# Side work of two engines spread over the pair loop, a reordered DMA queue and one inverse root for the heads

### Which function is being tuned?

```python
# attention part, for 16 heads of 16
x_ln = layernorm(x);  q = x_ln;  k = v = ctx
ig, fg = cat(q, k, v) @ Wi + bi, cat(q, k, v) @ Wf + bf
log_f_cum = cumsum(log_sigmoid(fg))
log_D = tril(log_f_cum[s] - log_f_cum[t]) + ig[t]
max_log_D = max over t;  D = exp(log_D - max_log_D)
C = (q @ k.T) / sqrt(16) * D
Cn = C / (maximum(abs(sum C), exp(-max_log_D)) + 1e-6)
h = Cn @ v;  h = (h - mean) * rsqrt(var + 1e-6) * ln_scale
x = x + h
# feed-forward part, weights rounded to -1, 0, 1 times their mean magnitude
bitlinear(x, w): x to rms norm, rounded to 8 bits by its largest entry, times rounded w
x = x + bitlinear(silu(bitlinear(z, w1)) * bitlinear(z, w2), w3),  z = layernorm(x)
```

### Which lines change?

The pieces of g go out behind w1 and w2 and ahead of the second half of v and of w3, all four reloads of the first half on the sync queue. ScalarE's weight sums, the building of kbd and the laying of rows change places, and the sums of w3 go to VectorE. The running maximum is split in two functions. The normaliser n and the deviation of the heads are taken by one inverse root, of the variance of the sum plus 1e-6 times n squared, with the floor bounded at 1e18; the reciprocal goes. The tiles mx, res and most of sm move to PSUM. GpSimd takes v's first heads for the second half. Weight means, variance, inverse scale, head norm and statistics stand at other steps. The warming products are counted anew and go to bank 6.

```diff
-MEANS_AT = 3
+MEANS_AT = 4
+FLOOR_MAX = 1e18
...
+        gate_bank = (bank[4], bank[7])
+        mx, res = ([b[:, c:c + P] for b in gate_bank] for c in (2 * P, 3 * P))
+        sm = bank[7][:, :].rearrange("p (k n) -> p k n", k=8)
...
+            load_v(0)
             sp.dma_start(lnb[:, :], lnw.partition_broadcast(P)).then_inc(s["ld_ln"], 16)
             sp.dma_start(id16[:, :], ch).then_inc(s["ld_ln"], 16)
-            for wf, wT, name in ((w1f, w1T, "ld_w1"), (w2f, w2T, "ld_w2"), (w3f, w3T, "ld_w3")):
+            def load_weight(wf, wT, name):
                 j = wT.shape[0] // P
                 sp.dma_start(wf[:, :].rearrange("p (j n) -> p j n", j=j),
                              wT.rearrange("(j p) n -> p j n", p=P)).then_inc(s[name], 16)
-            sp.wait_ge(s["gparts_ready"], 1)
-            sp.dma_start(gd[0, :, :], gparts[:, 0, :, :].rearrange("r p c -> r (p c)")).then_inc(s["gd0_ready"], 16)
-            for tl in range(HALF // 2):
-                lay_g(sp, 0, tl)
-            sp.wait_ge(s["gparts_ready"], 2)
-            sp.dma_start(gd[1, :, :], gparts[:, 1, :, :].rearrange("r p c -> r (p c)")).then_inc(s["gd1_ready"], 16)
-            for tl in range(HALF):
-                lay_g(sp, 1, tl)
+
+            def lay_pieces(bh):
+
+                sp.wait_ge(s["gparts_ready"], bh + 1)
+                sp.dma_start(gd[bh, :, :], gparts[:, bh, :, :].rearrange("r p c -> r (p c)")
+                             ).then_inc(s[f"gd{bh}_ready"], 16)
+                for tl in range(HALF):
+                    lay_g(sp, bh, tl)
+
+            load_weight(w1f, w1T, "ld_w1")
+            load_weight(w2f, w2T, "ld_w2")
+            lay_pieces(0)
+            load_v(1)
+            load_weight(w3f, w3T, "ld_w3")
+            lay_pieces(1)
...
+                for c in range(n.start, n.stop, 2 * PAIRS):
+                    m = slice(c, c + 2 * PAIRS)
+                    last = g.tensor_tensor(vbd[S:, m, DV:DV + DH], vs[S:, m, :],
+                                           vsum[S:, m].unsqueeze(2).to_broadcast([S, 2 * PAIRS, DH]), ALU.subtract)
+                last.then_inc(s["vbd1_ready"], 1)
...
+            def centre_v0(half):
+                n = slice(half * B * PAIRS // 2, (half + 1) * B * PAIRS // 2)
+                for c in range(n.start, n.stop, 2 * PAIRS):
+                    m = slice(c, c + 2 * PAIRS)
+                    last = g.tensor_tensor(vbd[0:S, m, 0:DH], vs[0:S, m, :],
+                                           vsum[0:S, m].unsqueeze(2).to_broadcast([S, 2 * PAIRS, DH]), ALU.subtract)
+                last.then_inc(s["vbd0_ready"], 1)
+                pool.wait_ge(s["vbd0_ready"], half + 1)
...
             split_g(0)
+            make_kbd(0)
+            pool.wait_ge(s["kbd1_ready"], KG)
             centre_v(0)
             split_g(1)
-            make_kbd(0)
             make_kbd(1)
             pool.wait_ge(s["kbd1_ready"], 2 * KG)
             centre_v(1)
-
-            pool.wait_ge(s["vbd0_ready"], 2)
+            centre_v0(1)
...
-                a.activation(sm[:, 7, :], sm[:, 6, :], ACT.Ln).then_inc(s["lw_ready"], 1)
+                a.activation(ss[:, 3, :], ss[:, 2, :], ACT.Ln).then_inc(s["lw_ready"], 1)
                 act.wait_ge(s["lw_ready"], bh + 1)
-                a.activation(sm[:, 8, :], sm[:, 7, :], ACT.Exp, scale=-0.5).then_inc(s["sw_ready"], 1)
+                a.activation(sm[:, 3, :], ss[:, 3, :], ACT.Exp, scale=-0.5).then_inc(s["sw_ready"], 1)
...
             make_kbd(0)
             lay_maximum(0)
-            for tl in range(HALF // 2, HALF):
-                lay_g(act, 0, tl)
+            weight_sum(0)
             log_forget(1)
-            weight_sum(0)
-            make_kbd(1)
-            for c in range(CHUNKS):
-                decay(c)
-                if c == 1:
-                    floor_of(0)
-                    lay_heads(1)
-                    weight_sum(1)
-                if c == 2:
+            weight_sum(1)
+            lay_heads(1)
+            decay(0)
+            decay(1)
+            floor_of(0)
+            for k in range(CHUNKS // 2 - 1):
+                decay(2 * k + 2)
+                decay(2 * k + 3)
+                if k == 0:
+                    make_kbd(1)
+                if k == 1:
+                    weight_sum(2)
+                if k == 2:
                     lay_maximum(1)
-                if 2 <= c <= 5:
-                    weight_sum(c)
-                if c == 5:
+                    weight_sum(3)
+                if k == 3:
                     floor_of(1)
-                if c == PAIRS + 1:
                     evacuate_heads(0)
                     square_heads(0)
-                if c == PAIRS + 3:
+                if k == 5:
                     inverse_head_deviation(0)
...
+            def split_maximum(bh):
+                dve.wait_ge(s["res_ready"], bh + 1)
+                second, third = (parts[:, bh, p, :] for p in (1, 2))
+                ins = v.tensor_copy(second, res[bh])
+                v.scalar_tensor_tensor(out=nfm[:, bh, :], in0=mx[bh], scalar=-1.0, in1=fcum[:, bh, :],
                                        op0=ALU.mult, op1=ALU.subtract).then_inc(s["nfm_ready"], 1)
+                link(ins)
+                v.tensor_tensor(third, res[bh], second, ALU.subtract).then_inc(s["parts_ready"], 1)
...
+            def bound_floor(bh):
+                n = slice(bh * NG, (bh + 1) * NG)
+                dve.wait_ge(s["floor_ready"], bh + 1)
+                v.tensor_scalar(floor[:, n], floor[:, n], FLOOR_MAX, None, ALU.min).then_inc(s["floor_bound"], 1)
...
             def normaliser(bh):
 
                 dve.wait_ge(s["h_evac"], VBANKS * (bh + 1))
-                dve.wait_ge(s["floor_ready"], bh + 1)
+                dve.wait_ge(s["floor_bound"], bh + 1)
                 link(v.scalar_tensor_tensor(out=sm[:, 0, :], in0=hs[:, :, DH], scalar=-1.0, in1=hs[:, :, DH],
                                             op0=ALU.mult, op1=ALU.max))
                 link(v.scalar_tensor_tensor(out=sm[:, 1, :], in0=sm[:, 0, :], scalar=DH ** -0.5,
                                             in1=floor[:, bh * NG:(bh + 1) * NG], op0=ALU.mult, op1=ALU.max))
                 link(v.tensor_scalar(sm[:, 2, :], sm[:, 1, :], HEAD_EPS, DH ** 0.5, ALU.add, ALU.mult))
-                link(v.reciprocal(sm[:, 3, :], sm[:, 2, :]))
-                link(v.tensor_tensor(sm[:, 4, :], sm[:, 3, :], sm[:, 3, :], ALU.mult))
+                link(v.tensor_scalar(ss[:, 0, :], sm[:, 2, :], HEAD_EPS, None, ALU.mult))
+                v.tensor_tensor(ss[:, 1, :], sm[:, 2, :], ss[:, 0, :], ALU.mult).then_inc(s["n2_ready"], 1)
 
             def head_variance(bh):
+
                 dve.wait_ge(s["sq_ready"], bh + 1)
-                link(v.tensor_reduce(sm[:, 5, :], sq[:, :, :], X, ALU.add))
-                link(v.tensor_tensor(sm[:, 5, :], sm[:, 5, :], sm[:, 4, :], ALU.mult))
-                v.tensor_scalar(sm[:, 6, :], sm[:, 5, :], 1.0 / DH, HEAD_EPS, ALU.mult, ALU.add
-                                ).then_inc(s["w_ready"], 1)
+                dve.wait_ge(s["n2_ready"], bh + 1)
+                link(v.tensor_reduce(sm[:, 0, :], sq[:, :, :], X, ALU.add))
+                v.scalar_tensor_tensor(out=ss[:, 2, :], in0=sm[:, 0, :], scalar=1.0 / DH, in1=ss[:, 1, :],
+                                       op0=ALU.mult, op1=ALU.add).then_inc(s["w_ready"], 1)
 
             def inverse_scale(bh):
 
                 dve.wait_ge(s["sw_ready"], bh + 1)
-                link(v.tensor_tensor(sm[:, 7, :], sm[:, 8, :], sm[:, 8, :], ALU.mult))
-                link(v.scalar_tensor_tensor(out=sm[:, 7, :], in0=sm[:, 7, :], scalar=-0.5, in1=sm[:, 6, :],
+                link(v.scalar_tensor_tensor(out=ss[:, 0, :], in0=ss[:, 2, :], scalar=-0.5, in1=sm[:, 3, :],
                                             op0=ALU.mult, op1=ALU.mult))
-                link(v.scalar_tensor_tensor(out=sm[:, 9, :], in0=sm[:, 7, :], scalar=1.5, in1=sm[:, 8, :],
+                link(v.tensor_tensor(ss[:, 1, :], ss[:, 0, :], sm[:, 3, :], ALU.mult))
+                link(v.scalar_tensor_tensor(out=sm[:, 4, :], in0=ss[:, 1, :], scalar=1.5, in1=sm[:, 3, :],
...
+            def last_weight_sums():
+
+                dve.wait_ge(s["ld_w3"], 16)
+                for half in range(2):
+                    w = w3f.shape[1] // 2
+                    v.tensor_reduce(wabs[:, 4 + half:5 + half], w3f[:, half * w:(half + 1) * w], X, ALU.add,
+                                    apply_absolute_value=True).then_inc(s["wabs3_ready"], 1)
...
                 if k == 0:
                     running_maximum(1)
                 if k == 1:
+                    split_maximum(1)
+                    bound_floor(0)
+                if k == 2:
                     mean_of_v(1)
-                if k == 2:
-                    first_heads_v(1)
+                if k == 3:
+                    last_weight_sums()
                 if k == MEANS_AT:
                     weight_means()
```

(82 more changed lines are left out.)

### Where does the old version spend its time?

How to read it: one execution, slowest core, us unless ns; L and a number is a source line. 1 busy time by engine, 2 the same in 40 slices (tenths; PEclk the granted TensorE clock), 3 DMA queues, 4 the chain that set the end, 5 groups by cost and what they waited for, 6 DMA issues and landing times.

```text
span 125.3 us, 3115 instructions
## 1 busy us (share of the span) xinstructions
PE 101.6 (81%) x1240; PEld 60.3 (48%) x1240; DVE 82.5 (66%) x202; ACT 63.3 (51%) x117; POOL 70.2 (56%) x113
## 2 busy tenths in 40 slices
PE   6979459879399999999999793497666759898891
PEld 2438245237184857584949630231221426555670
DVE  0277993139365140499673707979899998989961
ACT  0415930398794204713126072337642587979940
POOL 8800229058032009980499996904788665787770
PEclk9999985599965555555555558657985999999999
DMA  2999999101000000000000000000000000011123
GB/s 53 348 337 400 405 393 295 23 0 40 15 0 5 3 0 5 0 5 0 3 5 0 5 0 0 0 0 0 0 0 3 0 0 5 0 42 42 42 84 126
DMA packets 6641, 8.40 MB, mean 67 GB/s; under 512 B 1484, under 2 KB 5324, under 8 KB 6628
## 3 DMA queue, kind: packets, MB, share of 16 engines
q1 hardware_dynamic: 5812, 7.78, 17.6%
q10 hardware_dynamic: 816, 0.44, 1.4%
HBM read 6.97 MB, written 1.25 MB: 66 GB/s over the span
## 4 chain that ended last, share of the span: by engine, by line
DVE 25%; POOL 24%; PE 19%; DMA 12%; issue 10%; ACT 7%; SPq 1%; ACTq 1%; POOLq 0%; DVEq 0%
DMA xs<-x 6%; DMA gd<-gparts 5%; POOL x L346 5%; PE bank L937 5%; PE bank L993 4%; POOL vs L321 4%; DVE kbd L841 3%; PE bank L1078 2%; PE bank L1093 2%; POOL hw L339 2%; PE bank L947 2%; PE bank L958 2%; POOL w3q L325 2%; POOL w2q L325 2%; DVE fs L854 2%
## 5 line engine op out<-in xcount | busy, mean ns | idle before, releaser
L774 DVE TENSOR_TENSOR C<-bank,D 128x512 f32<-128x512 f32 x16 | 10.4, 686 | 19.2 <-PE bank L937 11.3
L882 PE MATMUL bank<-warm 128*128 128x512 bf16 x60 | 21.3, 518 | 1.2 <-DVE warm L607 1.2
L1093 PE MATMUL bank<-w1q,xqT 128*128 128x512 bf16 x32 | 10.5, 413 | 7.9 <-DVE kbd L841 5.2
L506 ACT ACTIVATE D<-bank 128x512 f32<-128x512 f32 x16 | 9.4, 591 | 13.4 <-PE bank L958 13.4
L993 PE MATMUL bank<-vbd,C 128*64 128x34 f32 x256 | 14.5, 290 | 0.9 <-DVE C L774 0.9
L993 PEld LDWEIGHTS bank<-vbd,C 128*64 128x64 f32 x256 | 13.4, 212 | 3.7 <-issue 2.4
L937 PE MATMUL bank<-qT,kbd 32*64 32x64 f32 x512 | 15.1, 301 | 0.0
L937 PEld LDWEIGHTS bank<-qT,kbd 32*64 32x64 f32 x512 | 13.6, 209 | 0.7 <-issue 0.2
L882 PEld LDWEIGHTS bank<-warm 128*128 128x128 bf16 x60 | 7.2, 125 | 12.7 <-issue 9.0
L579 ACT ACTIVATE sq<-kbd 128x1024 f32<-128x1024 f32 x8 | 8.4, 1056 | 8.8 <-DVE kbd L841 8.8
L346 POOL TENSOR_TENSOR x<-hn,xs 128x256 f32<-128x256 f32 x8 | 6.0, 776 | 10.1 <-DVE hn L717 10.1
(11 more groups left out here) (133 smaller groups left out, 188.4 us busy)
## 6 DMA issues: line engine op xcount, KB each, us to landing
xs<-x SPq DMA_DIRECT2D x2, 512.0 KB, 6.3
kT<-ctxT SPq DMA_DIRECT2D x2, 512.0 KB, 7.5
vs<-vpair SPq DMA_DIRECT2D x2, 512.0 KB, 9.4
w1f<-w1T SPq DMA_DIRECT2D x1, 1024.0 KB, 12.1
w2f<-w2T SPq DMA_DIRECT2D x1, 1024.0 KB, 14.2
w3f<-w3T SPq DMA_DIRECT2D x1, 1024.0 KB, 16.5
out<-C SPq DMA_DIRECT2D x8, 128.0 KB, 1.7
gd<-gparts SPq DMA_DIRECT2D x2, 96.0 KB, 4.1
```

The source lines that it names most:

```text
L774: v.tensor_tensor(C[:, c % 2, :], bank[2 + c % 2][:, :], D[:, c % 3, :], ALU.mult).then_inc(s["C_ready"], 1)
L882: mm(bank[b][:, :], warm[:, 0:P], warm[:, :], start=True, stop=True)
L1093: last = mm(bank[2 * f + n][:, :], xqT[:, i, j * P:(j + 1) * P], w[:, j, f * 512:(f + 1) * 512], start=(j == 0), stop=(j == JE - 1))
```

### How long did it take before?

| what | us |
|---|---|
| time, median of 3 runs | 129.81 (127.72 to 130.87) |
| the profiled execution: time, span | 127.71, 125.3 |
| TensorE, VectorE, GpSimd, ScalarE busy | 101.6, 82.5, 70.2, 63.3 |
| ScalarE idle ahead of L439, released by the DMA into gd | 5.98 |
| start of C (L774) in steps 4 and 5 of the pair loop | 51.67, 57.61 |
| granted clock of TensorE, 30 to 40, 40 to 70, 100 to 126 us | 0.76, 0.50, 1.00 |

### Did it help?

The kernel now needs 8.9% less time.

The changed kernel takes 116.43 us (median of 4 runs, 116.07 to 117.65) against 129.05 us of the kernel before (4 runs); the ratio is 0.911 with a 95% interval of 0.900 to 0.923. Some executions of a kernel are a few per cent slower than the rest; the ratios leave them out and the medians do not, so the two can differ by 0.01. The profiled execution took 116.07 us with a span of 114.3 us, 11.0 us less than the span before. VectorE, ScalarE and GpSimd are busy about as long as before (79.4, 61.3 and 73.6 us); TensorE is busy 85.3 us instead of 101.6, with almost the same instructions (1247 against 1240).

What follows compares the result with a forecast made beforehand. The prediction took GpSimd to set the middle, with the residual waiting for hn. hn 1.5 us earlier plus 1.3 us from the second normaliser made 2.8 us, from 129.8 to 127.0 us, range 123.0 to 130.3.

Steps and rivals of the forecast that it cites:

- the other side: Pair loop: the other way the forecast could miss, a loop keeping the full clock for longer, giving 123 us.
- the loop falls into its step of 5.94 us at half clock: Pair loop: first pairs gain another 1 to 2 us, then each step takes 5.94 us at half clock.
- The start of the loop: Start of the pair loop: with v1 and w3 behind the pieces of g, first log decay about 3.5 us before 25.62.
- The head norm one pair later: Middle of the kernel: costs up to 5.94 us of hn's gain, less about 1 us; hn likeliest 1.5 us earlier.
- The shift passes down GpSimd's chain: Behind hn: quantisations, power and second half's normaliser follow in series, so hn's shift of likeliest 1.5 us reaches the end.
- The shorter normaliser: Second half's normaliser: loses its 0.55 us reciprocal, variance and inverse scale one operation each; 1.3 us in all.
- the work shared with GpSimd: Part of the 1.3 us for the second normaliser: 0.2 us that the move to PSUM may relieve.
- The strongest way named for no gain: Pair loop: clock falls earlier with fewer large warming products, steps stay 5.94 us, hn 2 to 3 us later; 131 us.

### Why was the prediction wrong?

The prediction was 127.0 us with a range of 123.0 to 130.3; the kernel took 116.43. It had the direction, and it named a loop that keeps the full clock as the other side, but priced it at 123 us, 6.6 us above what came, and did not ask what would bring it.

**The step that failed: the loop falls into its step of 5.94 us at half clock.** The prediction took the fall of the clock near 36 us for a property of the loop. The runs show that it was the consequence of one idle stretch of TensorE. In the kernel before, between the decays of chunks 2 and 3 (the second step of the loop), ScalarE waited for the second half's maximum and then took a weight sum, and TensorE stood idle for 1.57 us; behind it the granted clock went from 1.00 to 0.50 (of the two levels 2.4 and 1.2 GHz, to 1.2) and stayed there for the rest of the loop. **The main cause of the gain of 12.6 us is that the respread side work removes this stretch, so the clock stays full through the loop.** With the side work alone put back at its old places in the changed kernel, the idle stretch and the half clock were back, and the time was 128.14 us, a ratio of 0.996 to the kernel before. With the side work left as changed and TensorE made to wait once for 2.18 us at that point, the time was 128.76 us, ratio 1.002. The other way round, the kernel before with that stretch filled by eleven unused products took 123.99 us against 129.24, ratio 0.965, until a second idle stretch of 2.92 us brought the half clock after all. The changed kernel with the side work at its old places and the same eleven products took 120.60 us (117.87 to 121.85): most of what the old places cost is the clock, not all. In its profiled execution the clock fell near 43 us with only 0.34 us idle ahead of it, so what else can bring the fall is open. In the changed kernel a step takes 3.43 us instead of 5.94, and from C of step 0 to C of step 4 the loop takes 15.38 us instead of 23.83.

The trace of the kernel before could have led there: in its windows, TensorE's busy time dips to 0.79 us of 2 from 32 to 34 us, and the clock falls in the next window. The same pair, an idle stretch of 2.95 us from 14 us and a fall at 18 us, stood earlier in the same trace:

```profile
14.00:16.00 2.00, 0.04 (x1) 0.00 (x0) 1.86 (x7) 2.00 (x5) 1.03 (x3) 1.00 1.03 403
16.00:18.00 2.00, 1.01 (x44) 1.01 (x44) 1.93 (x5) 0.76 (x2) 0.44 (x2) 1.00 1.01 406
18.00:20.00 2.00, 2.00 (x75) 1.76 (x64) 1.68 (x3) 0.03 (x1) 1.36 (x1) 0.52 1.07 357
```

Each line gives start and end, length, the busy us of TensorE, its weight loads, VectorE, ScalarE and GpSimd, then the granted clock, DMA share and GB/s. By the Trainium skill, page "TensorE: Matmul & The Clock Gate", section "Part 1: The HAM clock gate", half rate is the default state and activity releases the full one. By that a wait of the engine can cost more than its length; the run with the single wait agrees, with 12.3 us for 2.18. The same section ties the clock to how busy the engine has been recently. In that run the profile had TensorE busy 4.00 us of 4 from 34 to 66 us and the clock stayed at 0.50; here the measurement decides.

**The start of the loop: right.** The prediction gave 3.5 us for the first log decay; it came 3.43 us earlier (25.62 to 22.19), and C of step 0 another 1.18 us, within the 1 to 2 us named. With the old order of the queue put back (and fourteen more warming products to keep TensorE busy in the wait), C of step 0 started 4.0 us later and the kernel took 121.89 us, 5.5 us more; about 1 us of it is lost in the feed-forward stage. This gain shows only because the clock holds: with the side work at its old places the loop starts just as early, and the time is that of the kernel before within 1.1 us.

**The head norm one pair later: right in kind, mis-sized.** The prediction took up to 5.94 us off for it. At full clock a pair costs 3.43 us, and the stretch from C of step 4 to the first residual grew by 2.46 us. The head norm then waited 1.41 us for GpSimd's hw, whose chain begins with the weight means, one step later as well; that wait the prediction did not have. The first residual was forecast 1.5 us earlier and is 10.6 us earlier. That 1.5 was not sound for a loop at half clock either. The sum took pairs 5 to 7 us earlier, though the terms named ahead of it, 3.5 and 1 to 2 us, give 4.5 to 5.5, and it took about 1 us off for shorter arithmetic ahead of the head norm. With the side work put back and the clock at 0.50, the pair of step 4 was 5.24 us earlier (46.43 against 51.67), the arithmetic from the last pair to the head norm was 0.26 us shorter (1.97 against 2.23), and the first residual came 0.94 us later than in the kernel before. That the time there, 128.14 us, lies near the forecast 127.0 is therefore partly luck.

**The shift passes down GpSimd's chain: right.** From the first residual to the end of its power it took 14.68 us before and 14.73 after.

**The shorter normaliser: mis-sized.** The estimate was 1.3 us, of which 0.2 for the work shared with GpSimd; the stretch from that power to the second residual fell by 2.03 us. The 0.2 was the term too small. Three operations that stayed in kind (the maximum with the floor, the one that scales it, and the product behind) took 0.70, 0.57 and 0.68 us on sm in SBUF and take 0.23, 0.23 and 0.22 us with sm in PSUM, 1.27 us less, while GpSimd was at work on hw in both traces. In the kernel before, four operations of the same size on sm in SBUF took only 0.22 to 0.23 us each from 83.9 to 84.9 us, when GpSimd was idle. The reciprocal of 0.55 us is gone. The home of the tile and the arithmetic were not tried apart in a run.

**Not foreseen: 1.58 us are lost again behind the second residual.** The clock is in it here too. Behind an idle stretch of 3.32 us, TensorE's fourth group of eight products of the feed-forward stage took 2.96 us at a granted clock of 0.62 (from 85.61 us) where it took 1.89 us at 1.00 in the kernel before (from 97.95). The traces of both kernels and of six variants of them divide by this group: where it ran at full clock (the kernel before, the one without nine warming products, the one with the single wait) the stretch from the second residual to the end is 39.05 to 39.24 us, and where it ran at half clock for most of its length (the other five) it is 40.3 to 41.6. No run changed this alone. The stage's first eight products ran at 0.50 in both kernels (from 80.59 and 70.46 us), so they do not make the difference.

**The strongest way named for no gain** was a clock that falls earlier because large warming products are fewer at the loop's start. It did not come: with six of them where eight were, the clock stayed at 1.00 to about 52 us. Without the nine new ones further ahead the kernel took 116.74 us, the same, at 1.00 from 25 us into the loop's last step.

### What carries over to other kernels?

Look at the granted clock beside TensorE's busy time, window by window, before pricing anything by a step's duration: where the clock falls behind a short idle stretch, the stretch is priced by all that follows it, and here 2.2 us cost 12.3. Such a stretch is found by asking what another engine does between two results that TensorE needs; side work belongs behind the second result, or the gap is filled with unused products. When one stretch is closed, look for the next, since the half clock hides it: filling the first alone gave 4 to 5 us, until VectorE's normaliser opened another.

### What did the runs show of the hardware?

- The clock did not come back by the loop's own work. In the run with a single wait, products of 32x64, 64x34, 64x512 and 120x512 kept TensorE busy 4.00 us of 4 from 34 to 66 us (the profile models where its products end, so busy is not the same as fully used), and the granted clock stayed at 0.50. In the kernel without the nine warming products it was back at 1.00 by 25 us, behind six warming products of 128x512 and four loop products of 64x512 and 120x512.
- An idle stretch's length alone did not tell its cost. 1.57 and 2.18 us among the loop's products, most of them of 32x64 and 64x34, were followed by the fall; 2.4 us with products of 128x512 before and behind were not, nor were 1.68 us behind the warming products, in the very trace in which the 2.18 us were. In one execution the clock fell with only 0.34 us idle in the 4 us ahead. What decides between them is left open.
- A small transfer behind large ones in a queue took longer. The write of the pieces (96 KB) had 6.66 us from its issue to the issue of the reload when v and all the weights were queued ahead, 5.53 us for the second half behind v's second half and w3, 2.56 us with these two behind it, and 1.66 us on an empty queue.
- Three operations of VectorE on 128x64 numbers in SBUF took 0.57 to 0.70 us while GpSimd was at work on tiles in SBUF, and four others 0.22 to 0.23 us while it was idle; with the tile in PSUM the three took 0.22 to 0.23 us beside a busy GpSimd. The operation ahead of them, which reads another SBUF tile, did not change (0.45 and 0.46 us).
